# A transformer layer with four expert attentions: where weight splits, bias additions, row stores and one output copy stand in each engine's order of work

**Trace summary.** The page is one execution under the profiler, slowest core; times in us unless marked ns, Lnnn a source line. Parts: engine busy times, 40 slices in busy tenths (PEclk is TensorE's granted clock), DMA queues, the critical chain, the costliest instruction groups (busy, mean ns, idle before and its releaser), DMA issues. The chain is left out here.

```text
span 3596.4 us, 102907 instructions
## 1 busy us (share of the span) xinstructions
PE 3166.4 (88%) x40987; PEld 2581.9 (72%) x40987; DVE 1898.1 (53%) x3868; ACT 1607.5 (45%) x3285; POOL 1610.6 (45%) x1238
## 2 busy tenths in 40 slices
PE   8619999999999995999998488888888888888887
PEld 6517777777777774778777477777777777777776
DVE  5105454545454543566666365555555655555555
ACT  3214444444444442322221355555555555555553
POOL 1002222222222222455555365666666666666664
PEclk9759999999999997999999699999999999999998
DMA  4592121212121212122212554555555555555551
GB/s 152 202 346 63 54 63 54 63 54 63 54 63 54 62 55 75 47 81 69 106 59 76 183 185 163 175 171 177 167 187 182 176 179 185 180 178 174 178 174 62
DMA packets 279580, 448.64 MB, mean 125 GB/s; under 512 B 94979, under 2 KB 160644, under 8 KB 260614
## 3 DMA queue, kind: packets, MB, share of 16 engines
q1 hardware_dynamic: 240070, 341.59, 29.7%
q10 hardware_dynamic: 22912, 51.72, 3.8%
q0 software_dynamic: 16320, 51.40, 3.7%
HBM read 328.52 MB, written 119.22 MB: 124 GB/s over the span
## 5 line engine op out<-in xcount | busy, mean ns | idle before, releaser
L2165 POOL TENSOR_TENSOR e_w<-e_raw,e_w 128x1024 fp32r<-128x1024 f32 x274 | 648.9, 2381 | 294.2 <-ACT e_w L2437 291.7
L2247 PE MATMUL e_bank_k<-e_xt,e_w 128*128 128x256 f32 x3360 | 508.7, 306 | 4.6 <-issue 2.6
L2247 PEld LDWEIGHTS e_bank_k<-e_xt,e_w 128*128 128x128 f32 x3360 | 463.1, 208 | 14.2 <-issue 8.9
L630 PE MATMUL c_bank_k<-c_cth,c_wk 128*128 128x512 f32 x1536 | 415.4, 412 | 0.8 <-DVE c_vend L923 0.8
L630 PE MATMUL c_bank_k<-c_wv,c_cth 128*128 128x512 f32 x1536 | 414.0, 411 | 0.0
L791 ACT ACTIVATE c_probs<-c_bank_s,c_negmax 128x257 f32<-128x257 f32 x512 | 236.8, 473 | 332.5 <-DVE c_negmax L877 240.6
L2494 ACT ACTIVATE e_ex<-e_ex 128x512 f32<-128x512 f32 x280 | 176.6, 632 | 361.3 <-DVE e_ex L2653 361.3
L871 DVE COPY c_v<-c_bank_k 128x512 f32<-128x512 f32 x256 | 177.1, 692 | 292.2 <-PE c_bank_k L630 290.2
L630 PEld LDWEIGHTS c_bank_k<-c_cth,c_wk 128*128 128x128 f32 x1536 | 271.5, 190 | 82.4 <-issue 26.4
L630 PEld LDWEIGHTS c_bank_k<-c_wv,c_cth 128*128 128x128 f32 x1536 | 269.9, 189 | 80.2 <-issue 26.0
L2328 PE MATMUL e_bank_t<-e_ident,e_ex 128*128 128x128 f32 x1120 | 189.7, 297 | 148.8 <-ACT e_pt L2500 144.1
(11 more groups left out here) (251 smaller groups left out, 5944.3 us busy)
## 6 DMA issues: line engine op xcount, KB each, us to landing
e_raw<-w SPq DMA_DIRECT2D x140, 1024.0 KB, 5.3
rows_scratch<-c_pad ACTq DMA_DIRECT2D x4, 9520.0 KB, 32.1
e_vw<-values_scratch SPq DMA_DIRECT2D x140, 256.0 KB, 3.4
c_ct<-ctx_t SPq DMA_DIRECT2D x128, 256.0 KB
e_xr<-rows_scratch SPq DMA_DIRECT2D x35, 512.0 KB, 7.2
values_scratch<-e_vs SPq DMA_DIRECT2D x70, 256.0 KB, 5.8
e_bo<-bias_o SPq DMA_DIRECT2D x35, 256.0 KB, 7.2
n_x<-x SPq DMA_DIRECT2D x8, 1024.0 KB, 5.5
```

Of the source, the lines that this page charges most:

```text
L630: last = nc.tensor.matmul(bank_k[k][:], lhs, rhs, start=(c == 0 and q == 0), stop=(c == CC - 1 and q == 2))
L2165: nc.gpsimd.tensor_tensor(w[m][1][part], raw[m][part], w[m][0][part].bitcast(F32), ALU.subtract).then_inc(s_w_split, 1)
L2247: last = nc.tensor.matmul(bank_k[bank][:, part * NB:(part + 1) * NB], w[m][a][:, c, g * P:(g + 1) * P], xt[d][:, c, :], start=(c == 0 and ...
```

**Timings so far.**

| | value |
|---|---|
| median time | 3590.56 us |
| profiled execution | 3598.14 us, its span 3596.4 us |
| PE busy | 3166.4 us, 88% |
| DVE busy | 1898.1 us, 53% |
| ACT busy | 1607.5 us, 45% |
| POOL busy | 1610.6 us, 45% |
| PE busy in 3000 to 3500 us | 436.84 of 500 us |
| DVE, ACT, POOL busy there | 292.26, 274.95, 324.21 us |

**Computes.**

```python
logits = x @ router_w + router_b
probs = jax.nn.softmax(logits, axis=-1)
_, top2 = jax.lax.top_k(probs, 2)
for e in range(e_total):
    member = (top2 == e).any(-1)
    w_tok = jnp.where(member, probs[..., e], 0.0)
    ...
    q = (xg @ wq[e] + bq[e]).reshape(b, s, h, hd)
    k = (xg @ wk[e] + bk[e]).reshape(b, s, h, hd)
    v = (xg @ wv[e] + bv[e]).reshape(b, s, h, hd)
    att = jnp.einsum('bqhd,bkhd->bhqk', q, k) * sm_scale
    att = jnp.where(validg[:, None, None, :], att, -1000000000.0)
    att = jax.nn.softmax(att, axis=-1)
    y = jnp.einsum('bhqk,bkhd->bqhd', att, v).reshape(b, s, d)
    y = y @ wo[e] + bo[e]
    out = out.at[bidx, order].add(wg[..., None] * y)
```

**Modification.** On ACT the second QQ half and both VQ halves of a later block move from behind the four exponentials to places between them; the last of the four exponentials moves behind the first `turned` of the next block, and the copy `result` of the block before behind both; `output_hi` of the first tile moves from before the second tile's turns into them, and one OQ half moves behind the third. On POOL the first `rows_out` moves from the block's start to behind both OQ halves, beside the second, and `output_lo` goes between the OQ halves. On DVE both `add_bias` move from the block's start to behind `settings`, and the copy of the first tile's turned sums (`output`) goes ahead of the fourth `shift`. No operation is added or removed.

```diff
@@ POOL, in block s
                 if s > 0:
                     output_lo(s * TB - 1)
-                    rows_out(s - 1, 0)
                 if more:
                     for k in range(2):
                         w_lo(s + 2, KQ, k)
+                w_lo(s, OQ, 0)
                 output_lo(s * TB)
-                for k in range(2):
-                    w_lo(s, OQ, k)
+                w_lo(s, OQ, 1)
                 if s > 0:
+                    rows_out(s - 1, 0)
                     rows_out(s - 1, 1)
@@ ACT, ahead of block 0
-            for r in range(HG):
+            for r in range(HG - 1):
                 exp(0, r)
@@ ACT, in block s
+                turned(s, 0, 0)
+                exp(s * TB, HG - 1)
                 if s > 0:
                     result(s - 1, 0)
-                turned(s, 0, 0)
+                turned(s, 0, 1)
                 if s > 0:
                     output_hi(s - 1, 1)
-                turned(s, 0, 1)
...
                     values(n, 0)
-                output_hi(s, 0)
...
                     queries(n, 1)
+                output_hi(s, 0)
+                turned(s, 1, 2)
                 w_hi(s, OQ, 1)
-                turned(s, 1, 2)
...
                     exp(n * TB, 0)
+                if more:
+                    w_hi(s + 2, QQ, 1)
+                if going:
                     exp(n * TB, 1)
                 if more:
                     rows_hi(s + 2, 1)
+                    w_hi(s + 2, VQ, 0)
                 if going:
                     exp(n * TB, 2)
-                    exp(n * TB, 3)
                 if more:
-                    w_hi(s + 2, QQ, 1)
-                    w_hi(s + 2, VQ, 0)
                     w_hi(s + 2, VQ, 1)
@@ DVE, in block s
-                if s > 0:
-                    for j in range(TB):
-                        add_bias(s - 1, j)
                 turned(s, 0, HG - 1)
                 for r in range(HG):
                     shift(s * TB + 1, r)
                     if r == 1:
                         normalise(s, 0)
-                output(s, 0)
+                    if r == 2:
+                        output(s, 0)
...
                 settings(s)
+                if s > 0:
+                    for j in range(TB):
+                        add_bias(s - 1, j)
```

**Effect.** New time over old: 0.9399, so faster.

| | before | after |
|---|---|---|
| median time | 3595.32 us (3590.11 to 3612.15, 4 runs) | 3380.56 us (3375.54 to 3390.73, 4 runs) |
| profiled span | 3596.4 us | 3373.8 us |
| PE busy | 3166.4 us, 88% | 3087.4 us, 92% |
| mean distance from one block to the next, 2100 to 3300 us | 44.24 us | 37.41 us |

The ratio of after to before is 0.9399, 95% interval 0.9359 to 0.9438. The last line of the table is taken from the starts of PE's code scores (L2308) in the traces: 26 blocks in 1150.16 us before, 32 in 1197.03 us after. The difference, 6.83 us a block, times 33 blocks is 225 us, and the profiled spans differ by 222.6 us. So the gain is all in the regular blocks; the first 1990 us hold 1802.27 us of PE work before and 1799.75 after.

The account below looks back on a forecast made before the run. PE was taken to set the pace, busy 439 of 500 us. Savings of 4.0 + 1.2 + 0.6 = 5.8 us a block, less 0.7, gave 5.1 x 33 = 168 us, so 3422 us, range 3390 to 3485.

Parts of the forecast that it names:

- The long wait for ScalarE's copy: PE's 3.48 us wait per block before its second turn closes; with the short wait, 4.0 us a block saved.
- The clock term: Behind PE's long gap the granted clock, 0.54 for 3.5 us, returns to full; counted as 1.2 us a block.
- The discount for new waits: 0.7 us a block taken off for new short waits: K halves close behind copies, weights and value rows barely in time.
- the two waits of the sum: PE's waits for ACT's copies of turned groups, 4.0 us a block, and for the output copy, 0.6 us.
- add nothing to the path: Bias additions and stores move to where DVE and POOL have room (289 and 324 of 500 us busy), at no cost.
- The output copy: PE's wait for DVE's output copy, 18.7 us or 0.6 us a block, goes because the output comes earlier.
- The way to the other side: POOL's chain and the value loads come too late, PE waits over 6 us a block: 3620 us; chance of slower 0.03.

**Why the prediction was right in direction and short in size.**

The forecast was 3422 us, range 3390 to 3485; measured were 3380.56 us. "Faster" came true, and the time lies below the range.

**The main cause.** In each of about 33 expert blocks TensorE had two things to wait for, nearly one behind the other: ScalarE's first turned copy, which stood behind three weight halves and the result copy, and VectorE's fourth turned copy, which stood behind two bias additions that wait for gathered rows. The change takes both waits away, and with TensorE no longer idle its clock stays up. ScalarE's moves alone brought 92 us, the moves on GpSimd and VectorE alone 21 us, both together 215 us. The second wait hid behind the first: in 1400 us of the kernel before, TensorE waited for the fourth copy for only 3.7 us. With the additions alone put back into the changed kernel, it took 3708.8 us against 3380.6.

**The long wait for ScalarE's copy closes: right.** The forecast was that the copy would end before TensorE finished the K half ahead of its next turn. In one block it ends at 2769.20 us, and TensorE goes on without a wait at 2769.83. All waits for these copies went from 130.6 us in 1400 us to 6.3 us in 1200 us.

**The clock term: this is the step that failed.** The prediction counted 1.2 us a block for the slow stretch behind the gap. TensorE's busy time fell by 2.4 us a block, from 38.7 to 36.3, with the same instructions. 33 times the missing 1.2 us is 39 us, and the forecast was 41 us too high. It had read the dip off one block, 3.5 us at a clock of 0.54, which is 1.6 us, and then taken off a part because "the dip is shorter in some blocks". The trace shows the opposite. Of the 32 dips between 2100 and 3300 us none is shorter than the one that was read, and 11 are twice as long. Two blocks before the one that was read, the dip takes in two turns of four matmuls and two K halves of twelve; these take 0.60 and 1.67 us in the kernel after:

```profile
2729.58 1.08 PE L2328 MATMUL e_bank_t<-e_ident,e_ex 128*128 128x128 f32 x4 [3.48 <-ACT e_pt L2500]
2730.32 2.91 PE L2247 MATMUL e_bank_k<-e_xt,e_w 128*128 128x256 f32 x12
2733.02 1.06 PE L2328 MATMUL e_bank_t<-e_ident,e_ex 128*128 128x128 f32 x4
2733.73 2.39 PE L2247 MATMUL e_bank_k<-e_xt,e_w 128*128 128x256 f32 x12
```

By these rows that block loses 2.9 us. The profile of the whole stretch from 2500 to 3000 us had the answer: a mean clock of 0.94 over 439.23 us of busy time, in some 11.3 blocks; 6% of that is 26 us, or 2.3 us a block. The added matmuls in the gap showed that the term is the clock and that idleness brings it: with 24 more matmuls a block the mean granted clock rose from 0.94 to 0.99, the four matmuls of the turn behind the gap went from 1.08 to 0.63 us, and the kernel took 29 us less than without them. Loads and stores were about as dense as before (a DMA share of 0.55 against 0.54). And with the additions put back, the clock was 0.50, that is 1.2 GHz of 2.4, in a stretch in which the DMA share was 0.00. The Trainium skill, "TensorE: Matmul & The Clock Gate", Part 1, says of this clock that "the default state is throttled, and activity releases the throttle"; the trace agrees, with 0.54 in the 3.5 us behind the gap and 1.00 there once the gap was filled.

**The discount for new waits: about right.** It was 0.7 us a block. New is the wait for value rows, 0.65 us, and 0.2 us are left at the turned copies. Yet idle time fell by 4.5 us a block and not by 3.9 (4.6 less the discount), because the two waits of the sum were not all: small ones, which the sum left out, came to 25.6 of the 174.94 us of idle time in 1400 us, 0.8 us a block, and mostly went as well. Together the idle time and the clock gave 6.83 us a block by the traces, where the forecast had 5.1. The total missed by no more than 41 us also because the medians differ by 215 us and the two traced executions by 222.6.

**The additions and stores "add nothing to the path": nearly right in the changed kernel, but what the move was for was missed.** The stores stand ahead of the weight splits that the value rows wait for, so they have a part in those 0.65 us. The additions' move was taken for a matter of room. It was a condition of the gain. Additions at the block's start did hardly any harm before, because TensorE was late already: in one block they ended at 2826.6 us, and TensorE, at its K half until then, began the sums at 2827.6. As soon as ScalarE's wait is gone, they are what TensorE waits for: 2.4 us a block with ScalarE's moves alone, 1.05 us with the gap filled by matmuls, 7.5 us with all other moves made. That the total came out near is luck in this part: the change happens to hold this move too. A later forecast for ScalarE's moves alone gave 3385 to 3430 us; the kernel took 3503.2 us.

**The output copy, 0.6 us a block: right.** With it alone put back the kernel took some 24 us more, 0.7 us a block, and TensorE's wait for it was back with 19.3 us in 1200 us, 0.6 us a block.

**The way to the other side**, GpSimd's chain and the value loads coming too late by over 6 us a block, named the right chain. It costs 0.65 us a block.

What stays open is what the moves within GpSimd's list are worth by themselves, as they were not run apart from the additions', and how the gain of ScalarE's moves divides among them, but for the spread of the weight halves (40 us with all else changed). It also stays open how much the stores alone have to do with the wait for value rows.

**What to carry to other kernels.**

A wait in the profile is what ended last; before its removal is priced, look for what the same engine would wait for next, in the lists of the other engines too. Here a blocking wait for a gather stood ahead of a copy on the path, and hid behind the first wait almost entirely. In an engine's list an operation that waits for memory and that nobody needs soon belongs behind the ones that others wait for, and it is moved together with them; here the two parts, each without the other, gave 113 of the 215 us. Where TensorE has a gap in every block, take the clock loss from the mean granted clock of a long stretch times its busy time, beside the gap itself: here it added 2.4 us a block to the 4.5 us of idle time saved.

**What the runs showed of the hardware.**

Two things were not expected. The first is that the bias addition on VectorE, 128 x 512 with both tensors in SBUF, took 0.74 us or up to 7.25 us, and that what GpSimd was doing when it began decided which. These are its instances between 2300 and 3200 us (min/median/max in ns), first with the additions put back, then with the output copy put back:

```profile
L2691 DVE SCALAR_TENSOR_TENSOR e_x<-e_bo,e_wt,e_x x37: 737/6807/7250, 2333.9 to 3194.0; 128x512 f32<-128x512 f32 x37
```

```profile
L2691 DVE SCALAR_TENSOR_TENSOR e_x<-e_bo,e_wt,e_x x48: 742/750/754, 2307.4 to 3185.9; 128x512 f32<-128x512 f32 x48
```

In the kernel before they had a median of 1578 ns, in the kernel after of 1814 ns. The traces of all eight kernels hold 347 of them in that stretch. 129 took 1.31 us or more. All of these but one began while GpSimd was in an arithmetic operation on whole tensors, and each ended 0.54 to 0.56 us after the end of such an operation. Where several of GpSimd's operations followed without a break, the addition lasted through all of them: the one of 6.95 us began at 2811.71 us, inside one subtraction, and ended at 2818.66, three operations later. The other 218 took 0.74 or 0.75 us, and none of them began with such an operation running, though one began during 133 of them.

It goes the other way round too. GpSimd's subtraction of half a weight matrix took 2.33 to 2.44 us in 1321 instances, and 2.49 to 2.95 us in the 69 that began while an addition was at work that GpSimd had not held up. So whichever began first kept its length and the other became longer. VectorE's subtractions that read one operand from a PSUM bank took 687 ns before, after and with the additions put back. No run changed GpSimd's work alone; the cause rests on these starts and lengths. The Trainium skill, "GPSIMD Engine Reference", section "1. Specifications", says that GpSimd's SBUF interfaces are shared with VectorE, with contention for VectorE's instructions with two SBUF inputs. The trace agrees with it: the instruction with two such inputs is the one that stretched, from 0.74 to 6.95 us.

The second is that more work can take less time: some 820 matmuls whose results nobody uses made the kernel 29 us faster, as with them the mean granted clock was 0.99 where it had been 0.94.
